# Moving the diagonal copies ahead in the SyncE queue, and shifting copies and evictions between engines, in a modulated attention layer on eight cores

## The diff under test

The SyncE order changes: diagonal(2) to diagonal(5) stand ahead of loads and stores that stood before them. K blocks are stored two token groups at a time in a layout [partition, group, c, token], so that loads move 2 KB at a stretch; ot to oc does so too (1 KB for the last batch's halves). The first batch's K goes from ks to kt_in directly in 16 transfers, ten by SyncE and six by GpSimd, and its k_scratch store and load fall away. One K block is projected ahead of round 0, so that the fills shift by one up to round 3. Every fill is evicted in its own round. GpSimd copies kt_in to kt from quarter 4 on. O blocks of batches 0 and 1 are evicted by ScalarE with scale and bias into yo (which lies in ks), and GpSimd adds x; batches 2 and 3 are finished on VectorE as before. Parts of the O weights' preparation move on VectorE to the end of round 0.

```diff
-FIRST_FILL = 2 * C
-FILLS = [[FIRST_FILL + 2 * r, FIRST_FILL + 2 * r + 1] for r in range(ROUNDS)]
+FOUR_BANKS = 2 * C
+FILLS = [[9, 10], [11, 12], [13, 14], [15], [16, 17], [18, 19], [20, 21], [22, 23]]
...
-    k_scratch = nc.dram_tensor("k_scratch", (B, C, P, N), F32, kind="Internal").ap()
+    k_scratch = nc.dram_tensor("k_scratch", (B, P, G, C, P), F32, kind="Internal").ap()
...
-        ks = sb("ks", [P, 2, C, N])
+        ks = sb("ks", [P, 2, G, C, P])
...
+        yo = ks[:, 0, :, :, :].rearrange("p g c t -> p (g c t)").rearrange("p (c n) -> p c n", c=C)
...
-            return eng.dma_start(k_scratch[b, c], ks[:, b % 2, c, :])
+        def k_store(eng, b, n):
+            blocks = slice(2 * n, 2 * n + 2)
+            return eng.dma_start(k_scratch[b][:, :, blocks, :], ks[:, b % 2, :, blocks, :])
+
+        def first_kt_dma(eng, hh, g):
+            return eng.dma_start(kt_in[32 * g:32 * g + 32, HC * hh:HC * hh + HC, :], ks[32 * hh:32 * hh + 32, 0, g, :, :])
 
         def kt_load(eng, b, g):
-            src = k_scratch[b].rearrange("c (h d) n -> d (c h) n", d=D)
-            return eng.dma_start(kt_in[32 * g:32 * g + 32, :, :], src[:, :, P * g:P * g + P])
+            src = k_scratch[b].rearrange("(hh d) g c t -> d hh g (c t)", d=D)
+            dst = kt_in[32 * g:32 * g + 32, :, :].rearrange("p (hh c) t -> p hh (c t)", c=C)
+            return eng.dma_start(dst, src[:, :, g, :])
...
-        def oc_dma(eng, b, hh, g, t0=0, t1=P):
-            return eng.dma_start(oc[32 * hh:32 * hh + 32, :, P * g + t0:P * g + t1],
-                                 ot[32 * g:32 * g + 32, b % 2, hh:H:HC, t0:t1])
+        def oc_dma(eng, b, hh, g):
+            return eng.dma_start(oc[32 * hh:32 * hh + 32, g, :, :], ot[32 * g:32 * g + 32, b % 2, HC * hh:HC * hh + HC, :])
+
+        def oc_last_dma(eng, half, hh, g):
+            return eng.dma_start(oc_last[32 * hh:32 * hh + 32, half, g, :, :],
+                                 ot_last[32 * g:32 * g + 32, half, HC * hh:HC * hh + HC, :])
...
-            def keep_k(b, c):
-
-                sp.wait_ge(s["proj_out"], C * b + c + 1)
-                k_store(sp, b, c).then_inc(k_stored[b], DMA)
+            def keep_k(b, n):
+
+                sp.wait_ge(s["proj_out"], C * b + 2 * n + 2)
+                k_store(sp, b, n).then_inc(k_stored[b], DMA)
+
+            def regroup_first():
+
+                sp.wait_ge(s["proj_out"], C)
+                for hh, g in OF_SP:
+                    first_kt_dma(sp, hh, g).then_inc(kt_landed[0], DMA)
...
 
-                sp.wait_ge(k_stored[b], C * DMA)
-                if b > 0:
-                    sp.wait_ge(s["kt_ready"], Q * b)
+                sp.wait_ge(k_stored[b], 2 * DMA)
+                sp.wait_ge(s["kt_ready"], Q * b)
                 for g in range(G):
                     kt_load(sp, b, g).then_inc(kt_landed[b], DMA)
...
+                if b < 2:
+                    sp.wait_ge(s["x_added"], C * b + c + 1)
+                else:
+                    sp.wait_ge(s["o_out"], c + 1 + (2 * C if b == B - 1 else 0))
...
             load()
-            for c in range(C):
-                keep_k(0, c)
-            regroup_k(0)
-            for c in range(C):
-                keep_k(1, c)
+            regroup_first()
+            keep_k(1, 0)
+            keep_k(1, 1)
+            regroup_k(1)
             diagonal(1)
-            regroup_k(1)
-            for c in range(3):
-                keep_k(2, c)
+            keep_k(2, 0)
             diagonal(2)
-            keep_k(2, 3)
+            keep_k(2, 1)
+            diagonal(3)
             regroup_k(2)
-            diagonal(3)
+            regroup_out(0)
             keep_k(3, 0)
+            diagonal(4)
             keep_k(3, 1)
-            regroup_out(0)
-            keep_k(3, 2)
-            diagonal(4)
-            keep_k(3, 3)
+            diagonal(5)
             regroup_k(3)
-            diagonal(5)
             regroup_out(1)
             store(0, 0)
             diagonal(6)
-            for c in range(1, C):
-                store(0, c)
+            store(0, 1)
+            store(0, 2)
             diagonal(7)
+            store(0, 3)
             regroup_out(2)
             for c in range(C):
                 store(1, c)
...
+                elif before < AFTER:
+                    pe.wait_ge(s["o_act"], before - FIRST_O + 1)
...
             projection(C + 3)
+            projection(2 * C)
...
+                if b == 2:
+                    act.wait_ge(kt_landed[0], len(OF_SP) * DMA)
+                    act.wait_ge(first_kt_pool, len(OF_POOL) * DMA)
+                if b == 3:
+                    act.wait_ge(k_stored[1], 2 * DMA)
                 bank = ps_a if in_other_bank(p) else ps_p
-                nc.scalar.activation(ks[:, b % 2, c, :], bank[:, p % 2, :], ACT.Identity,
+                nc.scalar.activation(ks[:, b % 2, :, c, :], by_group(bank[:, p % 2, :]), ACT.Identity,
                                      bias=consts[:, BIAS_K + c:BIAS_K + c + 1],
                                      scale=demod[:, 0, c, b:b + 1]).then_inc(s["proj_out"], 1)
+
+            def evict(p):
+                if p < FIRST_O:
+                    project_out(p)
+                else:
+                    project_o(p)
 
             def root(m, ready, done):
                 act.wait_ge(s[ready], 3)
                 nc.scalar.activation(newton[:, m, :, :], variance[:, m, :, :], ACT.Sqrt).then_inc(s[done], 1)
+
+            def project_o(p):
+
+                _, b, c, _ = ITEMS[p]
+                n = p - FIRST_O
+                act.wait_ge(s["proj_ps"], p + 1)
+                if n == 0:
+                    act.wait_ge(k_stored[2], 2 * DMA)
+                if n >= 4:
+                    act.wait_ge(s["x_added"], n - 3)
+                nc.scalar.activation(yo[:, n % 4, :], ps_p[:, p % 2, :], ACT.Identity,
+                                     bias=consts[:, BIAS_O + c:BIAS_O + c + 1],
+                                     scale=demod[:, 1, c, b:b + 1]).then_inc(s["o_act"], 1)
 
...
+            project_out(2 * C)
...
-                    if FILLS[r - 1][1] < FIRST_O:
-                        project_out(FILLS[r - 1][1])
                 values_out(q0)
                 values_out(q1)
                 spread(q0)
-                if FILLS[r][0] < FIRST_O:
-                    project_out(FILLS[r][0])
+                evict(FILLS[r][0])
                 spread(q1)
...
+                for p in FILLS[r][1:]:
+                    evict(p)
...
             def heads_together(q):
 
-                b, k = divmod(q, Q)
-                if k == 0:
-                    dve.wait_ge(kt_landed[b], G * DMA)
-                if q >= Q:
-                    dve.wait_ge(s["v_ps"], q - Q + 1)
-                nc.vector.tensor_copy(kt[:, QT * k:QT * k + QT, :],
-                                      kt_in[:, :, QT * k:QT * k + QT].rearrange("p h t -> p t h")
+                if q == 0:
+                    dve.wait_ge(kt_landed[0], len(OF_SP) * DMA)
+                    dve.wait_ge(first_kt_pool, len(OF_POOL) * DMA)
+                nc.vector.tensor_copy(kt[:, QT * q:QT * q + QT, :],
+                                      kt_in[:, :, QT * q:QT * q + QT].rearrange("p h t -> p t h")
                                       ).then_inc(s["kt_ready"], 1)
...
+            add_eps(1, ps_s[:, 0, :], "var_o_ps", "factors_o")
             heads_together(0)
             first_diagonal(0)
             heads_together(1)
             first_diagonal(1)
-            add_eps(1, ps_s[:, 0, :], "var_o_ps", "factors_o")
-            inverse_root(1, "root_o", "factors_o")
             heads_together(2)
             heads_together(3)
-            for i in range(2, C):
-                weight_low(wo, wo_t, i, "wo_hi", "wo_lo")
...
-                if r > 0 and FILLS[r - 1][1] >= FIRST_O:
-                    finish(FILLS[r - 1][1])
...
-                if FILLS[r][0] >= FIRST_O:
-                    finish(FILLS[r][0])
-                if r + 2 < ROUNDS:
-                    heads_together(q0 + 4)
-                    heads_together(q1 + 4)
...
-            for p in (AFTER - 1, AFTER, AFTER + 1):
+                if r == 0:
+                    inverse_root(1, "root_o", "factors_o")
+                    for i in range(2, C):
+                        weight_low(wo, wo_t, i, "wo_hi", "wo_lo")
+
+            for p in (AFTER, AFTER + 1):
                 finish(p)
             for i in range(C):
...
+            def heads_together(q):
+
+                b, k = divmod(q, Q)
+                if k == 0:
+                    pool.wait_ge(kt_landed[b], G * DMA)
+                pool.wait_ge(s["v_ps"], q - Q + 1)
+                nc.gpsimd.tensor_copy(kt[:, QT * k:QT * k + QT, :],
+                                      kt_in[:, :, QT * k:QT * k + QT].rearrange("p h t -> p t h")
+                                      ).then_inc(s["kt_ready"], 1)
...
+            def add_x(p):
+                _, b, c, _ = ITEMS[p]
```

(138 more changed lines are left out.)

3 lines of the change are left out of this document (removed).

## The computation

```python
def modulated_linear(x, s, aff_w, aff_b, w, b):
    style = s @ aff_w.T + aff_b
    w_mod = w[None, :, :] * style[:, None, :]
    demod = jax.lax.rsqrt(jnp.sum(w_mod * w_mod, axis=2) + EPS)
    w_mod = w_mod * demod[:, :, None]
    return jnp.einsum('bni,boi->bno', x, w_mod) + b

B, N, F = x.shape                 # 32, 512, 512
H, D = 16, 32
kx = modulated_linear(x, s, k_aff_w, k_aff_b, k_w, k_b).reshape(B, N, H, D)
q = k = v = kx
scores = jnp.einsum('bnhd,bnjd->bnhj', q, k) / math.sqrt(D)   # per token, head against head
A = jax.nn.softmax(scores, axis=-1)
out = jnp.einsum('bnhj,bnjd->bnhd', A, v).reshape(B, N, F)
out = modulated_linear(out, s, o_aff_w, o_aff_b, o_w, o_b)
return x + out
```

## The kernel as it stood

| | before |
|---|---|
| time, median of 3 (lowest to highest) | 213.1 us (212.71 to 213.59) |
| the profiled execution: time / span of its slowest core | 212.06 us / 210.3 us |
| busy TensorE matmul / VectorE / ScalarE / GpSimd | 158.2 / 122.7 / 89.1 / 77.8 us |
| DMA traffic | 28.17 MB in 26531 packets, 17456 under 2 KB |
| chain that ended last: TensorE, DMA, SyncE issue, unexplained issue, VectorE | 22, 20, 18, 16, 15% |

### One profiled run, no edit

The page is one execution under the profiler, slowest core; times in us unless marked ns, Lnnn a source line. Parts: engine busy times, 40 slices in busy tenths (PEclk is TensorE's granted clock), DMA queues, the critical chain, the costliest instruction groups (busy, mean ns, idle before and its releaser), DMA issues.

```text
span 210.3 us, 4060 instructions; the slowest of 8 cores (205.9 to 210.3 us)
## 1 busy us (share of the span) xinstructions
PE 158.2 (75%) x1598; PEld 130.6 (62%) x1598; DVE 122.7 (58%) x215; ACT 89.1 (42%) x149; POOL 77.8 (37%) x91
## 2 busy tenths in 40 slices
PE   7739999919997276950894299119998699798694
PEld 6635868617885156840882298019886587686693
DVE  0093376285938982922395578026999998815431
ACT  2191687214591760850183438003665567403300
POOL 7140590000280280493056008800650898490000
PEclk9966999997999666997599569856999999999969
DMA  5999964901691042179025602995410773163614
GB/s 89 300 284 342 326 225 128 224 2 50 165 205 37 23 133 47 53 156 249 19 77 102 152 3 81 199 232 130 111 53 22 177 174 121 62 122 59 224 53 150
DMA packets 26531, 28.17 MB, mean 134 GB/s; under 512 B 5296, under 2 KB 17456, under 8 KB 26512
## 3 DMA queue, kind: packets, MB, share of 16 engines
q1 hardware_dynamic: 25552, 26.33, 47.7%
q0 software_dynamic: 960, 1.57, 3.3%
HBM read 11.64 MB, written 8.39 MB: 95 GB/s over the span
## 4 chain that ended last, share of the span: by engine, by line
PE 22%; DMA 20%; SPq 18%; issue 16%; DVE 15%; ACT 5%; POOL 3%; DVEq 0%; ACTq 0%; POOLq 0%
SPq L181 8%; DMA kd<-kt 7%; PE ps_s L375 7%; SPq L177 5%; DMA kt_in<-k_scratch 5%; DVE split L628 4%; DMA vs<-in_k_aff_t 4%; DMA k_scratch<-ks 4%; PE ps_a L346 4%; PE ps_p L357 3%; SPq L173 3%; PE ps_a L357 2%; ACT ks L500 2%; DVE kt L667 2%; PE ps_p L346 2%
## 5 line engine op out<-in xcount | busy, mean ns | idle before, releaser
L831 POOL TENSOR_TENSOR weights<-ex,inv 128x512 f32<-128x512 f32 x16 | 17.0, 1061 | 87.2 <-issue 60.7
L375 PE MATMUL ps_s<-kd,kt 128*32 128x128 f32 x512 | 22.4, 347 | 28.7 <-DMA kd<-kt 28.7
L346 PE MATMUL ps_p<-split,wo 128*128 128x512 f32 (+1 forms) x168 | 36.7, 377 | 4.8 <-DVE xs L749 2.7
L375 PEld LDWEIGHTS ps_s<-kd,kt 128*32 128x32 f32 x512 | 18.8, 140 | 32.6 <-DMA kd<-kt 30.8
L346 PEld LDWEIGHTS ps_p<-split,wo 128*128 128x128 f32 x168 | 29.5, 202 | 10.4 <-DVE xs L749 3.3
L346 PE MATMUL ps_p<-split,wk 128*128 128x512 f32 x120 | 31.4, 418 | 5.5 <-ACT ks L500 5.5
L515 ACT ACTIVATE ex<-ex 128x512 f32<-128x512 f32 x16 | 10.1, 629 | 50.4 <-DVE ex L700 50.4
L346 PEld LDWEIGHTS ps_p<-split,wk 128*128 128x128 f32 x120 | 23.7, 202 | 11.7 <-ACT ks L500 6.8
L667 DVE COPY kt<-kt_in 128x512 f32<-128x512 f32 x16 | 13.0, 850 | 22.3 <-DMA kt_in<-k_scratch 22.2
L526 ACT ACTIVATE pt<-weights 32x512 f32<-32x512 f32 x32 | 20.1, 629 | 8.8 <-DVE weights L726 8.6
L693 DVE TENSOR_REDUCE mx<-ps_s 128x32 f32<-128x512 f32 x16 | 11.0, 687 | 17.5 <-PE ps_s L375 17.4
(11 more groups left out here) (60 smaller groups left out, 213.5 us busy)
## 6 DMA issues: line engine op xcount, KB each, us to landing
k_scratch<-ks SPq DMA_DIRECT2D x16, 256.0 KB, 2.6
kt_in<-k_scratch SPq DMA_DIRECT2D x16, 256.0 KB, 5.1
out<-xs SPq DMA_DIRECT2D x16, 256.0 KB, 2.6
kd<-kt SPq DMA_DIRECT2D x28, 128.0 KB, 2.5
xs<-in_x SPq DMA_DIRECT2D x3, 1024.0 KB, 17.9
oc<-ot SPq DMA_DIRECT2D x30, 64.0 KB, 2.6
oc<-ot POOLq DMA_DIRECT2D x18, 64.0 KB, 5.9
ot<-in_k_w_t SPq DMA_DIRECT2D x4, 256.0 KB, 8.3
```

Source lines behind the costliest of these rows:

```text
L346: last = nc.tensor.matmul(bank, w[:, a, i, P * c:P * c + P], moving, start=(i == 0 and a == d), stop=(i == C - 1 and a == 1))
L375: last = nc.tensor.matmul(ps_s[32 * pair:32 * pair + 32, q % 2, P * u:P * u + P], kt[:, tok:tok + 2, :].rearrange("p t h -> p (t h)"), kd[ ...
L831: nc.gpsimd.tensor_tensor(prob[:, r, :].rearrange("p (n j) -> p n j", j=H), ex[:, r, :].rearrange("p (n j) -> p n j", j=H), inv[:, r, :].u ...
```

## A guess before measuring

It took TensorE's waits for the diagonal copy into kd, late in SyncE's queue, as the bound; 12 us there, 2 late and at most 1 at the start take 213.1 to 199 us, range 191 to 208.

## On the chip

Run time went down by 15.0%.

The changed kernel takes 181.75 us (180.01 to 184.28, 4 runs) against 213.2 us (212.71 to 213.59): 0.850 of the time before, 95% interval 0.844 to 0.856, or 32.0 us of 213.2 less. The ratio leaves out the slowest of the four executions (184.28 us), in which two cores were granted a lower clock (0.89, the others 0.93 to 0.94); the medians alone give 31.5 us.

A forecast was written before the change was run, and what follows sets the result against it.

The forecast's parts named there:

- The kind of bound: Middle rounds: TensorE isn't the limit, busy 12.06 us of 20; the diagonal copy of K into kd ends last.
- TensorE's own 12 to 13 us: Middle rounds after the change: they meet TensorE's own work of 12 to 13 us and the softmax chain.
- the diagonals being put ahead in the queue: SyncE: the diagonal goes out when scores end, takes some 5 us beside 8.5 us of other TensorE work; wait mostly vanishes.
- The sum: Whole kernel: 213.1 us less 14 to 15 is 199 us.
- TensorE's 28.7 us of waits for kd: TensorE before scores: 28.7 us lost waiting for kd come down to about 17, 12 us won.
- the late rounds: Late stretch, VectorE busy 13.52 us of 15: fewer copies and finishes there give 2 us more.
- the start: Before the first scores: at most 1 us won, since one more projection goes ahead of them.
- a granted clock of 0.77: TensorE from 97 to 117 us: busy 12.06 us of 20 at this clock; no gain booked for it.
- the way to a slower kernel: GpSimd's copies, in series with its normalizing, take 3 us each and delay six rounds' softmax: 217 us, slower chance 0.06.
- VectorE's relief: VectorE loses 12 copies of 0.85 us, 10 us, and eight finishes; it counts only in the late stretch.

## Afterwards

### Why the prediction was wrong, and what the gain is

**The main cause.** The kernel before evicted the second K block of each round only in the next round, on ScalarE behind that round's exponentials. SyncE issues in order, so the block's store, the load of its batch and, behind them, the diagonal (the copy of K into kd that scores multiplies) all waited, and TensorE waited for the diagonal. In one such round scores end at 84.13 us, the block is evicted at 86.71, its store starts at 87.51, the load is issued at 89.55 and the diagonal at 91.85; its transfer takes 6.21 us beside the load (2.38 a round earlier), and the next scores start at 100.62. ScalarE had the time: the block's projection was done at 77.67, and the engine then stood idle before the exponentials.

```profile
83.99 0.63 ACT L515 ACTIVATE ex<-ex 128x512 f32<-128x512 f32 x1 [6.98 <-DVE ex L700]
86.71 0.77 ACT L500 ACTIVATE ks<-ps_p,consts,demod 128x512 f32<-128x512 f32 x1
```

That made a ring through four engines (scores, softmax on VectorE, exponentials and eviction on ScalarE, transfers of SyncE) with one round trip a round. With the eviction alone moved into its own round the kernel took 189.0 us in place of 212.8 (ratio 0.891, 23.3 of the 32.0 us won), though two diagonals stayed behind the next batch's load. With it moved for the last block of two batches alone it took 192.2, and the two rounds whose diagonals stood behind those blocks fell from 20.1 and 21.6 to 12.6 us each, while the two others lost less than 1 us.

**The kind of bound: right.** The forecast said that TensorE's idle time in the middle rounds, behind the diagonal, was what could be won, and that rounds would come down to TensorE's own 12 to 13 us. Four rounds of 20.5 us on average became rounds of 12.0.

**The part of the change that does it: half right.** The forecast gave the gain to the diagonals being put ahead in the queue. Order alone gives 17.1 us (195.5 us), eviction alone 23.3, both 26.8 (185.8 us). The order is needed where the eviction isn't late: with the eviction alone moved, round 1 still took 20.9 us, 10.70 of them a wait for the next round's diagonal, which stood behind a store. Putting the diagonals back among the loads in the changed kernel costs 4.8 us (185.2 us), of which about 2 are left on cores granted 0.91 or more of the clock. The forecast named the late eviction as what the diagonal stood behind, and didn't ask what moving it alone would do.

**The size: wrong, and this is the step that failed.** The sum let TensorE's 28.7 us of waits for kd "come down to about 17" and booked 12 us for it, 2 for the late rounds and at most 1 for the start. The waits for kd came down to 12.8, so 15.9 us were won in that term, and three terms were missing or too small. The wait of a projection for a ks eviction (5.5 us), which belonged to the same late eviction, went to nothing and wasn't counted. The wait at the start gave 4.0. And TensorE's busy time fell by 7.2 us for the same 1598 matmuls (158.2 to 151.0), the clock. With other waits 0.5 us longer that is the 32.1 us between the two profiled spans, 210.3 and 178.2. The same text had rounds coming down to 12 or 13 us; with a round of 20 us, four of them hold 28 to 32 us, and a check of the sum against that would have shown it too small.

**The clock: left out.** The forecast quoted a granted clock of 0.77 and booked nothing for it. After an idle stretch scores took up to 3.64 us in place of 1.95; four passes of eight did so before, two after. Scores are busy 22.4 us before and 18.9 after, K projections into ps_p 31.4 and 29.1. A wait of 8 us cost TensorE nearly 10.

**GpSimd and VectorE: right that it has room, wrong that it helps.** The copies took 1.13 us each on GpSimd (forecast 1.1; the way to a slower kernel needed 3). The forecast gave the late rounds 2 us for VectorE's relief; rounds 5 and 6 took 25.4 us before and after. With the heads put back on VectorE the changed kernel took 179.9 us, no slower. What the O blocks on ScalarE give was not tried by itself.

**The start: right in direction, 3 us short.** TensorE had waited 4.3 us for VectorE's small epsilon operation, which stood behind the first diagonals; put ahead, it leaves 0.3 us. First scores start at 46.86 us in place of 51.07, in spite of one more projection (2.9 us) before them. Round 0 gives it back, since its diagonal now stands behind a load and scores wait 4.14 us: with that diagonal ahead of the load again, round 0 took 8.4 us in place of 12.6.

**Left open.** Of 32.0 us, 26.8 are order and eviction. The 5.2 others lie between the direct first load, the shifted fill, the 2 KB runs and the O blocks on ScalarE, and were not taken apart. With order and eviction alone, rounds 5 and 6 took 29.2 us against the changed kernel's 25.4, and TensorE waited there 1.93 us for VectorE's xs, the operation that finishes an O block, so the O blocks are a candidate. A part may be the clock: on cores whose mean granted clock was 0.91 or more the two differ by 3.9 us (180.9 and 177.0). The shift of the fills also makes the last block of a batch the first of its round, so in the changed kernel two things make it early; late evictions in the changed kernel were not tried.

### What to carry to other kernels

Follow a wait for a transfer back through the in-order queue that issued it to the oldest wait in that queue: here the costly link was a 0.8 us eviction that another engine did a round late. Work that closes a ring between engines (evict, store, load, reshape, multiply) belongs in the round that made it, before the engine starts on what depends on the next turn of the ring. Check a sum of waits against round lengths: rounds of 20 us with 12 of work hold 8 us each, whatever part of it one row of releasers names.

### What the runs showed of the hardware beyond expectation

VectorE slows while GpSimd works beside it. Four two-input splits of a batch ran from 57.88 us on in the changed kernel, beside GpSimd's copies and additions of two inputs, and took 5.54 us; with the copies back on VectorE the same four ran behind them, beside nothing on GpSimd, and took 2.73. GpSimd slowed too: a bias addition took 1.48 us there, and 1.04 in the median of the kernel before.

```profile
57.45 2.53 POOL L894 COPY kt<-kt_in 128x512 f32<-128x512 f32 x2 [1.19 <-DMA kt_in<-k_scratch]
57.88 5.54 DVE L677 SCALAR_TENSOR_TENSOR split<-xs,style,split 128x512 fp32r<-128x512 f32 x4 [2.10 <-ACT split L482]
59.94 2.93 POOL L924 TENSOR_TENSOR xs<-xs,consts 128x512 f32<-128x512 f32 x2
```

This makes 2.8 of the 3.6 us between the two groups of splits (mean 968 and 743 ns); the rest fell on four splits at 26.12 us, long before the copies. The Trainium skill, "GPSIMD Engine Reference", section "Specifications", has GpSimd share its SBUF interfaces with VectorE and names contention with operations of two SBUF inputs; the times agree.

Some cores ran long stretches below full clock. With the eviction alone moved, from 144 us on, TensorE of the slowest core was busy 35.68 of 36 us at a granted clock of 0.81, which is neither of the two levels:

```profile
144.00:180.00 36.00, 35.68 (x314) 31.48 (x307) 21.51 (x39) 12.85 (x24) 16.99 (x26) 0.81 0.46 115
```

A pair of projection blocks then took 6.57 us, against 5.71 at full clock. The Trainium skill, "TensorE: Matmul & The Clock Gate", Part 1, tells of a peak-current limiter at 13/16 (0.81) of the clock that takes a whole die once three of its cores run dense matmuls. The value agrees. The condition doesn't fit all executions: in this one the four cores of one die had 0.81 between 150 and 170 us and the four of the other 1.00, with the same program; in the kernel before two cores of a die had 0.81 and the other two 1.00; and in the changed kernel no core fell below 0.91 there, though TensorE of six of the eight was busy for all of the 20 us. What brings it here stays open.
